# One launch of attention, feed-forward, state-space and feed-forward layers: the first half of each feed-forward set between the pieces of the group before it

### What does this kernel compute?

```python
x = x + _L0_attn_a_ref(_layernorm(x, axis=-1), ...)   # gated delta-rule attention, a state of 128 x 128 per sequence
x = x + _L0_ffn_ref(_layernorm(x, axis=-1), ...)      # silu(x @ wg.T) * (x @ wu.T) @ wd.T, int weights / 127, hidden 384
x = x + _L0_attn_b_ref(_layernorm(x, axis=-1), ...)   # state-space layer: convolution, 4 heads of 64, gate, RMS norm, W_out
x = x + _L0_ffn_ref(_layernorm(x, axis=-1), ...)      # the same feed-forward
```

### What does the change do?

The last step of the attention and of the state-space stage is no longer written as a step. Its pieces become parts of a function (`attention_end`, `last_group`), and the first half of the feed-forward behind it, stream 0 of pair 0, is written between these parts on TensorE, VectorE, ScalarE and GpSimd. TensorE's wait for x of all groups moves from the head of the feed-forward to just ahead of the loop, so the load of `narrow` and the branch now stand in the middle of group 15's chain, and both arms hold the rest of that chain. In the state-space stage the gate and the sum of squares of group 15 move from GpSimd to VectorE, and the output product goes ahead of the sum over partitions. The down weights are turned in `bank0_3` instead of `bank0_2`. The amount of work is the same.

```diff
@@ TensorE
-            in_order(attention_half, ahead)
+            in_order(attention_half, ahead, GROUPS + LAG_END - 1)
+            def attention_end(part):
+                n = GROUPS - 1
+                k = n % SETS
+                if part is None:
...
+                elif part == 0:
+                    pe.wait_ge(v1_done, done(n))
...
+                    last.then_inc(WT_mm, 1)
+                    pe.wait_ge(ffT_done, 6)
+                elif part == 1:
+                    pe.wait_ge(WT_done, done(n))
+                    pe.wait_ge(q_done, done(n))
...
+                    last.then_inc(PT_mm, 1)
+                elif part == 2:
+                    pe.wait_ge(PT_done, done(n))
...
+                    last.then_inc(OT_mm, 1)
+                else:
+                    pe.wait_ge(og_done, done(n))
...
+                    last.then_inc(y_mm, 1)
...
-                ffn_half(0, 0, None)
+                gate_up(0, 0, 0)
+                last_group(0)
+                gate_up(0, 0, 1)
+                last_group(1)
+                last_group(2)
+                gate_up(0, 0, 2)
+                last_group(3)
+                pe.wait_ge(hid_done[0], nth(FF_BLOCKS * PAIRS * run + 2))
+                pe.wait_ge(xn_rest[0], nth(pairs_before(run) + 1))
+                transposes(phase * PAIRS + 1, 0, 0)
+                pe.wait_ge(x_done, upto(phase * PAIRS, 1))
                 with pe.Fori(0, PAIRS - 1) as i:
...
-            def ffn(run):
-                for u in U:
-                    pe.wait_ge(x_done, upto((2 * run + 1) * PAIRS, u))
-
+            def ffn(run, last_group):
                 fits = pe.value_load(narrow[0:1, 0:1], min_val=0, max_val=1)
...
+            attention_end(None)
             pe.wait_ge(narrow_set, 1)
-            pe.wait_ge(ffT_done, 6)
             pe.wait_ge(consts_set, 3)
             pe.wait_ge(later_in, 16 * LATER_DMAS)
-            ffn(0)
+            ffn(0, attention_end)
...
+            def last_group(part):
+                f = GROUPS - 1
+                if part == 0:
+                    pe.wait_ge(x_done, past(2 * GROUPS + f - 1))
+                    pe.wait_ge(xt_done, done(token_at(f, 0)))
+                    head_outputs(f, 0)
+                elif part == 1:
+                    pe.wait_ge(ms_done, past(f - 1))
+                    head_outputs(f, 1)
+                elif part == 2:
+                    out_of(f)
+                else:
+                    mean_squares(f)
...
-            for h in range(1, SSD_HALVES):
+            for h in range(1, SSD_HALVES - 1):
                 space_half(*ssd_half(h), quad_at(h, 2))
-            ffn(1)
+            pe.wait_ge(xt_done, done(token_at(GROUPS - 1, 0)))
+            ffn(1, last_group)
@@ VectorE
+            def attention_end(part):
...
+                elif part == 1:
+                    dve.wait_ge(PT_mm, done(n))
+                    dve.wait_ge(OT_mm, done(n - 2))
+                    gated(PT_strip, PT[k % 2], k, end_bank).then_inc(PT_done, 1)
...
+                elif part == 4:
+                    dve.wait_ge(y_mm, done(n))
+                    dve.wait_ge(xb_done, done(n))
+                    nc.vector.tensor_tensor(x_all[:, at_cols(n)], end_bank[0][:, :], xb[k % 2],
+                                            ALU.add).then_inc(x_done, 1)
+                    weights_ready()
...
+                    first = i == 0 and u == 0
+                    if first:
+                        last_group(1)
                     hidden(0)
+                    if first:
+                        last_group(2)
                     if u == 0:
                         pair_shifts(run, i + 1)
                         low_x(i, 1)
...
+                    if first:
+                        last_group(3)
                     hidden(1)
+                    if first:
+                        last_group(4)
                     if i + 2 <= last_pair(run):
                         pair_stats(run, i + 2, u)
...
                     hidden(2)
+                    if first:
+                        last_group(5)
 
                 low_x(0, 0)
+                last_group(0)
                 for u in U:
                     pair_stats(run, 1, u)
-                meanwhile()
                 ffn_half(0, 0, None)
...
+            def gated_last(r):
...
+                nc.vector.tensor_tensor(yT[r][g % 2], yT[r][g % 2], siluz[r][g % 2], ALU.mult).then_inc(yT_done, 1)
...
+                if part == 0:
+                    add_residual(g - 1)
+                elif part == 1:
+                    skip(g, 0)
+                    gated_last(0)
+                elif part == 2:
+                    skip(g, 1)
+                    gated_last(1)
+                elif part == 3:
+                    dve.wait_ge(ysq_done, done(INNER_BLOCKS * g + 1))
+                    nc.vector.tensor_tensor(ysq[0][g % 2], ysq[0][g % 2], ysq[1][g % 2], ALU.add).then_inc(ysum_done, 1)
+                elif part == 4:
+                    mean_square(g)
+                else:
+                    add_residual(g)
@@ ScalarE
+            def attention_end():
+                n = GROUPS - 1
+                k = n % SETS
+                high_x(PAIRS, 0, 0)
+                copy_out(w0tok[k % 2], end_bank[0][:, 0:BATCHES * P], w0_mm, n, w0_done)
+                weights_out(2, begin_bank[1], downT[:, :, :].rearrange("p k d -> p (k d)"), down16[:, :])
+                copy_out(WT[k % 2], end_bank[2][:, :], WT_mm, n, WT_done)
+                high_x(PAIRS, 0, 1)
...
+                    if first:
+                        square(0)
                     gate(1)
                     high_hidden(0)
+                    if first:
+                        square(1)
@@ GpSimd
                         for j in range(SPLIT_BLOCKS):
                             low_hidden(i, u, j)
+                            if i == 0 and u == 0 and j == 0:
+                                first_rest()
...
-                if e is not None:
+                if e is not None and e < GROUPS - 1:
                     gated_y(e, 0)
...
-            ffn(1)
+            ffn(1, root_of_last)
```

More of the change, by code:

```diff
@@ L443, in build, with in_order @@
         DT_AT, DA_AT, CSUM_AT, SUM_AT, CHAIN, DIFFS, SPLITS = 15, 16, 17, 19, 19, 6, 6
-        def in_order(half, ahead=None):
-            for h in range(GROUPS + LAG_END):
+        def in_order(half, ahead=None, halves=GROUPS + LAG_END):
+            for h in range(halves):
                 if ahead is not None:
@@ L941, in ffn @@
                 next_x(1, PAIRS - 1)
+            attention_end()
             ffn(0)
@@ L1930, in space_half @@
                 if f is not None:
-                    pe.wait_ge(ysum_done, done(f))
-                    pe.wait_ge(ydt_done, done(INNER_BLOCKS * f + 1))
-                    for t in range(GROUP_TILES):
-                        last = mm(y_bank[1][:, t:t + 1], ysq[0][f % 2][:, cols(t)], ones_col[:, :], start=True, stop=True)
-                    last.then_inc(ms_mm, 1)
+                    mean_squares(f)
                 if b is not None:
```

136 lines of the change are left out of this document (100 added, 36 removed).

### What does the profiler show before the change?

The page is one execution under the profiler, slowest core; times in us unless marked ns, Lnnn a source line. Parts: engine busy times, 40 slices in busy tenths (PEclk is TensorE's granted clock), DMA queues, the critical chain, the costliest instruction groups (busy, mean ns, idle before and its releaser), DMA issues. The chain is left out here.

```text
span 849.8 us, 15933 instructions
## 1 busy us (share of the span) xinstructions
PE 755.9 (89%) x5114; PEld 553.2 (65%) x5114; DVE 616.2 (73%) x1725; ACT 530.7 (62%) x1023; POOL 559.6 (66%) x923
## 2 busy tenths in 40 slices
PE   3589999999999887999888899899979999869997
PEld 2478888888888774666644566566646556546665
DVE  3568878877887536888668787887888676638885
ACT  3234344444434244888548788788868788728886
POOL 1567667766776404787723797589758866848775
PEclk9979999999999897999759899999999999979999
DMA  4341221111111020000200000000000000000112
GB/s 124 89 126 43 60 69 30 29 43 43 30 29 45 16 83 29 0 1 0 76 1 9 1 1 10 0 1 9 3 0 2 9 1 2 1 1 26 50 50 76
DMA packets 59996, 25.83 MB, mean 30 GB/s; under 512 B 22288, under 2 KB 59152, under 8 KB 59664
## 3 DMA queue, kind: packets, MB, share of 16 engines
q1 hardware_dynamic: 59920, 24.90, 11.0%
HBM read 15.26 MB, written 9.63 MB: 29 GB/s over the span
## 5 line engine op out<-in xcount | busy, mean ns | idle before, releaser
L1444 DVE SCALAR_TENSOR_TENSOR arena<-bank,convw_sb,arena 128x510 f32<-128x510 f32 (+2 forms) x192 | 142.4, 744 | 31.7 <-ACT arena L954 27.0
L719 POOL TENSOR_TENSOR arena<-arena 128x768 f32<-128x768 f32 x64 | 114.8, 1814 | 12.6 <-ACT arena L981 12.4
L701 POOL TENSOR_TENSOR arena<-ff,arena 128x512 f16<-128x512 f32 x64 | 73.5, 1158 | 24.8 <-ACT arena L923 22.7
L1824 PE MATMUL bank<-xnT,win_sb 128*128 128x512 f32 x128 | 73.7, 660 | 2.9 <-DVE arena L1444 2.9
L918 ACT ACTIVATE ff<-bank 128x512 f32<-128x512 f32 x96 | 56.3, 586 | 29.5 <-PE bank L1747 29.3
L632 POOL TENSOR_TENSOR leafV<-leafV,leaf_tmp 32x14 f32<-32x14 f32 (+6 forms) x224 | 62.2, 277 | 17.5
L822 ACT ACTIVATE ff<-bank 128x256 f32<-128x256 f32 (+2 forms) x80 | 33.9, 424 | 57.4 <-PE bank L1568 36.3
L1276 DVE SCALAR_TENSOR_TENSOR ff<-bank,ff 128x512 f32<-128x512 f32 x96 | 64.7, 683 | 6.1 <-ACT ff L918 3.4
L725 POOL TENSOR_TENSOR arena<-arena 128x512 f32<-128x512 f32 x32 | 40.3, 1268 | 40.9 <-DVE arena L1451 40.5
L1855 PE MATMUL bank<-arena 128*64 128x256 f32 (+1 forms) x512 | 49.8, 338 | 19.4 <-DVE x_all L1333 18.5
L628 POOL TENSOR_TENSOR leaf_tmp<-leafV 32x14 f32<-32x14 f32 (+6 forms) x224 | 56.3, 251 | 16.4
(11 more groups left out here) (194 smaller groups left out, 2173.1 us busy)
## 6 DMA issues: line engine op xcount, KB each, us to landing
LT_dram<-arena SPq DMA_DIRECT2D x16, 256.0 KB, 2.3
ff<-R_dram SPq DMA_DIRECT2D x16, 256.0 KB, 2.8
out<-x_all SPq DMA_DIRECT2D x8, 512.0 KB, 3.2
x_all<-in_L_attn_a_x SPq DMA_DIRECT2D x7, 512.0 KB, 5.6
slabs<-in_tables SPq DMA_DIRECT2D x2, 1024.0 KB, 6.1
ff<-in_tables SPq DMA_DIRECT2D x2, 768.0 KB, 4.3
x_all<-in_L_attn_a_x SPq DMA_DIRECT2D x2, 256.0 KB, 3.8
R_dram<-tab SPq DMA_DIRECT2D x2, 256.0 KB, 6.8
```

What stands on the lines that cost most here:

```text
L701: nc.gpsimd.tensor_tensor(of_block(hl[u], j), hidT[u][:, j, :], of_block(hh[u], j), ALU.subtract).then_inc(hl_done[u], 1)
L719: nc.gpsimd.tensor_tensor(score[h], cb[g % 2], hgam[h], ALU.mult).then_inc(score_done, 1)
L1444: nc.vector.scalar_tensor_tensor(acc_of[:, :, s:SEQ], src_of[:, :, 0:SEQ - s], convw_sb[:, r, TAPS - 1 - s:TAPS - s], acc_of[:, :, s:SEQ], ...
L1824: mm(conv_bank[r % 2][:, :], win_sb[:, INNER + r * P:INNER + (r + 1) * P], xnT[b % XNT_SETS][:, :], start=True, stop=True).then_inc(conv_m ...
```

### How long did it take before?

| | before |
|---|---|
| median of 3 runs | 851.44 us (848.42 to 853.73) |
| the profiled execution, its own time | 851.88 us |
| its span, first to last instruction | 849.8 us |
| TensorE busy | 755.9 us (89%) |
| VectorE busy | 616.2 us (73%) |
| ScalarE busy | 530.7 us (62%) |
| GpSimd busy | 559.6 us (66%) |
| mean granted TensorE clock, share of full speed | 0.949 |

### What was predicted before the run?

Loops are paced by TensorE or a cycle through GpSimd; at two seams stream 0's half stands needlessly on the path. Gains 7.4 + 7.3 = 14.7 us off 851.88 give 837 us, range 833 to 845.

### What happened to the run time?

The kernel now needs 1.5% less time.

The changed kernel takes 837.44 us (median of 4 runs, 835.77 to 839.75), the kernel before beside it 852.02 (848.42 to 853.73): a ratio of 0.985, 95% interval 0.982 to 0.988. Timed again beside 17 other runs of the kernel before it was 0.984 (0.980 to 0.987). The kernel before is the less steady of the two: in this and four later sets of runs its medians were 852.02, 845.05, 850.38, 848.72 and 847.92 us, so a ratio to it depends on the set. The profiled execution took 835.77 us, 16.1 less than that of before. The forecast was 837 us, counted down from the 851.88 of the profiled execution before the change.

A forecast was written before the change was run, and what follows sets the result against it.

The forecast's parts named there:

- The place and the mechanism: Both seams: stream 0's halves, about 6 to 7 us each, stand on the path without need; loops stay untouched.
- the lower bound of the second seam: Second seam: gain of only 2.1 us, with half rate from the output product on and two half-rate stretches (3.4).
- the load with its branch: Group 15's chain on TensorE: loading the number and branching takes 1.2 us, from old distances of 1.26 and 1.10.
- The three small additions: First seam, group 15's chain: second pair 0.07, third pair 0.09, VectorE's work ahead of the addition 0.15 us more.
- The loop's entry: TensorE, now behind the wait for x: costs 0 to 0.65 us, taken as 0.35.
- the weights: First seam, VectorE behind group 15's addition: preparing weights takes 0.77 us, ahead of statistics and stream 0's last `hidden`.
- the forecast's own signs of being wrong: Among them, VectorE still in front of `hidden` while TensorE waits more than 1 us for the down product.
- One half-rate stretch behind the pause: Second seam: TensorE's pause before stream 1 brings one more stretch at clock 0.50, costing 1.7 us.
- More half rate: Rival at the seams: the clock falls more often, time 841 to 848 us; chance 0.20.
- The dear branch: Rival at both seams: load and branch take 3.13 us instead of 1.2, time about 841 us; chance 0.08.
- The loop that no longer fits: Rival in both feed-forwards: the loop's jump back must fetch, up to 3.13 us per pass, 881 us; chance 0.05.
- the half that isn't hidden: Rival at the seams: pieces block each other, delaying x of group 15; time stays 848 to 852 us; chance 0.07.

The follow-up runs named there:

- e4: Changed kernel with VectorE's preparation of the state-space weights moved to an earlier half of the attention; profiled 836.83 us, ratio 0.990 to the kernel before.
- c2: The kernel before profiled once more without an edit, to see the spread; profiled run 842.65 us.
- e8: The kernel before in its old order, TensorE's pauses at the seams filled with transposes of a constant tile; profiled 845.29 us, ratio 1.000 to the kernel before.
- e3: Changed kernel with 24 more matmuls filling TensorE's pause at the second seam; profiled 837.43 us, ratio 0.990 to the kernel before.
- e6: Changed kernel, second seam: sum over partitions ahead of stream 0's third pair, residual ahead of the third `hidden`; profiled 832.93 us, ratio 0.983 to the kernel before.
- e9: Changed kernel with each feed-forward's two TensorE arms swapped, so the jump stands at the entry; profiled 839.56 us, ratio 0.990 to the kernel before.
- e1: Changed kernel with the second seam put back to the old order, first seam alone interleaved; profiled 847.54 us, ratio 0.998 to the kernel before.
- e10: Changed kernel with the second seam's sum and residual sooner and weights prepared behind the first feed-forward's statistics; profiled 833.18 us, ratio 0.984 to the kernel before.

### Why was the prediction right, step by step?

**The place and the mechanism** were right: the halves of stream 0 no longer stand on the path, x of group 15 sets stream 1's start, and the loops are untouched (first to last down product 75.86 us, 75.92 before). 14.7 us were forecast for the seams and 14.2 measured. In its sums one term is off: the lower bound of the second seam comes to 9.0 - 3.64 - 3.4 = 2.0, not 2.1, on which nothing hangs.

**First seam, the chain.** Forecast: `WT` 1.77 late, x of group 15 2.1 late, stream 1 5.7 earlier. Measured: `WT` 315.77 - 310.20 - (315.78 - 311.47) = 1.26, x of group 15 1.16, stream 1 6.58. The mis-sized term is the load with its branch, put at 1.2 from the distance between x and the first matmul in the old order. 0.70 shows of it: in the new order its first 0.4 us lie under the transposes ahead of it, and the old distance held the passing on of a semaphore too. The three small additions (0.07, 0.09, 0.15) did not show: 1.26 at `WT`, 1.17 at `PT`, 1.16 at x. The loop's entry took 324.82 - 324.37 = 0.45 (0.35).

**First seam, what is late next.** That it is VectorE, with the weights ahead of `hidden`, was right and e4 shows it. Its length was wrong: 0.77 was taken for the weights, from their start to the next instruction's in the old order, where they did not wait for GpSimd. In the new order the same distance is 2.32, from 324.29 to 326.61. So one of the forecast's own signs of being wrong came true: TensorE waited for the down product by 1.89 us, not the 0.55 of its sum, with VectorE still in front of `hidden`. The Trainium skill (SBUF — State Buffer, Who interferes with whom) says that VectorE's `tensor_scalar` can use a port pair that it shares with GpSimd, and that the second to come waits for the whole instruction of the first. The rows agree: 1.89 us beside GpSimd's product, which came first, ending 0.09 behind it; 0.45 and 0.47 in before and in e4. The two misses have opposite signs, +0.9 and -1.6, so the down part came 6.80 earlier where 7.4 were forecast.

**First seam, the clock.** It stayed at 1.00, as the forecast assumed. What the forecast did not see is that its own base was a matter of chance: c2 and e8 show that of the 6.8 us some 2.6 are the old order's half-rate stretch, which other executions of it meet for a shorter time. That 837 came out is in part luck for the same reason. Against c2's 842.65 the seams give 4.1 + 7.5 = 11.6 us, and B takes back 4.7, since the changed kernel's execution had the stop behind the first feed-forward and c2's hardly; the two profiled executions that the forecast and the result stand for both had it (3.13 and 3.29).

**Second seam.** Moved to the same start, the forecast's stations and the measured ones are: second head outputs through 747.80 and 747.81, output product starts 749.7 and 749.58, sum over partitions through 753.4 and 753.28, x of group 15 756.5 and 756.28, stream 1 9.0 and 9.09 earlier. One half-rate stretch behind the pause was put at 1.7; C2 grew by 1.66. The gain is 7.43 where 7.3 were forecast. e3 and e6 confirm the cause.

**The rivals.** More half rate: not at the seams. The dear branch: not in this arrangement, but e9 shows that it would have cost 7.8 us at the first seam, not 1.9 (6.4 of jump, and matmuls at half rate behind it). The loop that no longer fits and the half that isn't hidden: refuted by the first to last down product and by A1.

### What carries over to other kernels?

Where a stage ends in a chain that hops between engines, set independent work of the next stage between its links and count on each link only what the trace shows it to have free; then ask which engine is late next, with the work that will now run beside it. A duration taken from a row holds only beside the neighbours that it had there: the weights took 0.77 us before and 2.32 behind the change. Take one profiled execution's half-rate stretches and stops as one draw; a second trace of the same kernel here differed by 9 us.

### What did the hardware show that I had not expected?

**The stop behind a jump comes and goes.** The same jump behind the first feed-forward cost 3.13 us in one execution of the kernel before and 0.49 in another, and with the half rate that followed B was 150.2 or 145.1. All nine traces that have the new first seam and the old order of the arms show it (3.04 to 3.42), while of four with the old first seam two do. Whether the new order brings the stop more often, and so loses in B some of what it gains, can't be told from so few; e1's lower clump, 5 us below its profiled run, may be executions without it.

The jump's own time stands in the trace: in the kernel before, in c2, in e8, and at e9's first entry (seen by line; duration three times in ns, then the start):

```profile
L1801 PEldq COMPARE_BRANCH  x1: 4607/4607/4607, 411.8 to 411.8; - x1
L1801 PEldq COMPARE_BRANCH  x1: 1972/1972/1972, 407.6 to 407.6; - x1
L1805 PEldq COMPARE_BRANCH  x1: 1052/1052/1052, 409.7 to 409.7; - x1
L1947 PEldq COMPARE_BRANCH  x1: 6518/6518/6518, 312.8 to 312.8; - x1
```

```profile
q8 instruction: 1, 0.02, 4.0%
```

How late the packet begins goes with the other transfers. From the jump's start to the packet's go 2.27 us behind the first feed-forward of the kernel before, with DMA at 311 GB/s, 0.98 behind the second, at 17 GB/s, and 4.09 at e9's first entry, at 387 GB/s (windows):

```profile
411.85:414.12 2.27, 1.64 (x21) 1.45 (x18) 1.69 (x15) 2.08 (x5) 1.89 (x3) 1.00 0.83 311
843.35:844.33 0.98, 0.98 (x17) 0.98 (x15) 0.00 (x0) 0.00 (x0) 0.00 (x0) 1.00 0.06 17
312.84:316.93 4.09, 0.00 (x0) 0.00 (x0) 2.32 (x19) 0.00 (x0) 1.40 (x2) 0.84 0.95 387
```

So the stop reads as the wait for a transfer of instructions, longer where other transfers run. This is read from times that go together; no run moved the transfer or the DMA traffic, and why the packet came ahead of the jump in c2 and e8 is open. The Trainium skill (Runtime: NRT & Kernel Launch, Instruction fetch mechanics) says that a taken branch out of the pages held waits for a fetch. The packets agree with it.

**The clock takes and gives by luck of position.** From 425 to 427.5 us the changed kernel had 1.00 and e10 had 0.50. e10 was 1.74 us ahead at the product just before (423.39 against 425.13) and 0.05 ahead behind it (430.25 against 430.30):

```profile
425.00:427.50 2.50, 1.77 (x15) 1.54 (x16) 1.98 (x5) 2.24 (x5) 2.29 (x5) 1.00 0.03 7
```

```profile
425.00:427.50 2.50, 2.50 (x15) 2.50 (x13) 1.86 (x3) 0.60 (x2) 2.25 (x5) 0.50 0.03 7
```

The first row is the changed kernel, the second e10. A gain ahead of a stage with half-rate stretches can vanish in it.
